# A language-model tower on one core: a loop over sequences written out, ScalarE's rounding moved by one tile, decay sums moved by one block, a bias product over 128 rows

## What was changed

The loop over the first seven sequences is replaced by seven copies of its body on all five engines, so that waits count against constants. On ScalarE the rounding of a tile runs one tile later, and the copy for the output projection (oT_split) stands ahead of the squares; in q_phase the matching transpose on TensorE stands behind the output projection. The four small decay sums stand behind block 5 instead of block 4 of the q and k blocks. The bias of the token layer, a product over 64 rows of which two are not zero, becomes one over 128 rows of which two are not zero.

```diff
-        bias_r = sb("bias_r", [64, D], f16)
-        sw_rows = sb("sw_rows", [64, P], f16)
+        bias_r = sb("bias_r", [P, D], f16)
+        sw_rows = sb("sw_rows", [P, P], f16)
...
-            with sp.Fori(0, NB - 1) as b:
+            for b in range(NB - 1):
...
-            with pool.Fori(0, NB - 1) as b:
+            for b in range(NB - 1):
...
                 if prev:
                     on_transpose(b, p3)
-                    yq_transpose(b, p2)
                     pe.wait_ge(h_ok, tiles(b, c0 + 2))
                 v_proj(b, c0 + 1)
                 if prev:
                     pe.wait_ge(st32_ok, states(b, c0))
                     out_proj(b, p3, dcs)
+                    yq_transpose(b, p2)
...
                 qk_proj(b, c0, 4)
+                qk_proj(b, c0, 5)
                 sums(b, c0)
-                qk_proj(b, c0, 5)
...
-            with pe.Fori(0, NB - 1) as b:
+            for b in range(NB - 1):
...
                 if prev:
                     oT_split(b, c0 - 1)
+                    round_y(b, c0 - 2)
+                v_split(b, c0 + 1)
+                if prev:
                     xqT_copy(b, c0 - 2)
-                v_split(b, c0 + 1)
...
+                    if t >= 1:
+                        oT_split(b, c - 1)
                     if nxt and t >= 1:
                         mean_square(b, n - 1)
-                    if t >= 1:
-                        oT_split(b, c - 1)
+                    if t >= 2:
+                        round_y(b, c - 2)
...
-                    if t >= 1:
-                        round_y(b, c - 1)
...
-            with act.Fori(0, NB - 1) as b:
+            for b in range(NB - 1):
...
-            with dve.Fori(0, NB - 1) as b:
+            for b in range(NB - 1):
```

## What the kernel has to compute

```python
# 1. token layer: unigram and two hashed n-gram rows, concatenated (1536 wide)
out = concat @ W + b                                   # 1536 x 512, bias b
h = out * rsqrt(mean(out * out) + 1e-6) * norm_w
# 2. linear attention with scalar decay, 4 heads of 128, on n = layernorm(h)
q, k, v = silu(n @ Wq), silu(n @ Wk), n @ Wv
ld = log_sigmoid(n @ Wf)                               # one decay per token and head
cum = cumsum(ld)                                       # in a chunk
o = (mask * (q k^T) * exp(cum_i - cum_j)) v + (q * exp(cum)) S
S = S * exp(tot) + (k * exp(tot - cum))^T v            # state to the next chunk
h = h + (o * rsqrt(mean(o * o) + 1e-6) * norm_w) @ Wo
# 3. ternary-weight layer on y = layernorm(h)
x_q = clip(round(y / beta), -127, 127);  beta = max(|y|) / 127
h = h + (x_q @ w_q^T) * alpha * beta
```

## The kernel as it stood

| | before |
|---|---|
| time, median of 3 runs | 1744.84 us (1743.23 to 1745.08) |
| the profiled execution: its time, its span | 1745.49 us, 1743.7 us |
| TensorE busy | 1580.4 us (91%) |
| VectorE busy | 1222.5 us (70%) |
| ScalarE busy | 886.7 us (51%) |
| GpSimd busy | 724.5 us (42%) |
| first and second activation of round_y, in a_phase | 0.81 and 0.72 us |
| squares of the token layer on ScalarE (mean_square, L941) | 0.58 us and 0.19 us for the sum |
| starts of successive TensorE products of 128x512 | 0.22 us apart |
| granted TensorE clock, 740 to 751 us; 756.0 to 757.5; 757.5 to 759.0; 759.0 to 760.5 | 1.00; 0.50; 0.50; 0.96 |
| instruction queues (q8 and q14) | 1.62 and 0.38 MB, for 30252 instructions |

### One profiled run, no edit

How to read it: one execution, slowest core, us unless ns; L and a number is a source line. 1 busy time by engine, 2 the same in 40 slices (tenths; PEclk the granted TensorE clock), 3 DMA queues, 4 the chain that set the end, 5 groups by cost and what they waited for, 6 DMA issues and landing times.

```text
span 1743.7 us, 30252 instructions
## 1 busy us (share of the span) xinstructions
PE 1580.4 (91%) x10213; PEld 843.0 (48%) x10213; DVE 1222.5 (70%) x2108; ACT 886.7 (51%) x1871; POOL 724.5 (42%) x1028
## 2 busy tenths in 40 slices
PE   5789999899998999989989899989989899999986
PEld 3345455454554545445444455545445454545543
DVE  5578676686866768667786767757687586867755
ACT  3254454555554555454544446545454554545554
POOL 4326163360724516155360634507254261734423
PEclk9899999999999999999999999999999999999998
DMA  7526254351624416254361534515254251544010
GB/s 263 142 52 160 49 158 109 105 149 35 173 73 132 130 59 165 49 141 123 94 155 41 154 96 119 142 50 152 73 139 122 89 141 46 164 102 120 15 37 24
DMA packets 145233, 189.39 MB, mean 109 GB/s; under 512 B 11904, under 2 KB 104384, under 8 KB 145088
## 3 DMA queue, kind: packets, MB, share of 16 engines
q1 hardware_dynamic: 129672, 137.04, 27.9%
q0 software_dynamic: 15360, 50.34, 11.5%
q10 hardware_dynamic: 56, 0.00, 0.0%
HBM read 123.25 MB, written 64.09 MB: 107 GB/s over the span
## 4 chain that ended last, share of the span: by engine, by line
PE 40%; DVE 25%; ACT 14%; issue 13%; DMA 5%; POOL 1%; SPq 0%; DVEq 0%; POOLq 0%; ACTq 0%
DVE catB L1156 5%; DVE catT L1161 3%; PE mmc L265 3%; PE mmc L266 3%; PE mmc L267 3%; PE mma L265 3%; PE mma L266 3%; PE mma L267 3%; PE sco L265 2%; PE mmb L265 2%; PE sco L266 2%; PE sco L267 2%; PE mmb L266 2%; PE mmb L267 2%; DVE bst L1167 2%
## 5 line engine op out<-in xcount | busy, mean ns | idle before, releaser
L465 POOL TENSOR_SCALAR_AFFINE_SELECT dec<-dec 128x512 f32<-128x512 f32 x64 | 44.1, 689 | 516.0 <-ACT dec L986 515.4
L1156 DVE STREAM_TRANSPOSE catB<-catq 128x512 f32<-128x512 f32 x180 | 198.4, 1102 | 1.5 <-DMA catq<-cat_scr 1.5
L1161 DVE SCALAR_TENSOR_TENSOR catT<-catB,catT 128x512 f16<-128x512 f32 x180 | 164.9, 916 | 29.4 <-ACT catT L937 29.4
L265 PE MATMUL mma<-wt,catT 128*128 128x512 f16 x384 | 150.2, 391 | 4.9 <-DVE catT L1152 2.1
L937 ACT ACTIVATE catT<-catB 128x512 f16<-128x512 f32 x180 | 111.8, 621 | 81.8 <-DVE catB L1156 81.8
L266 PE MATMUL mma<-wt,catT 128*128 128x512 f16 x384 | 149.2, 389 | 0.0
L267 PE MATMUL mma<-wt,catT 128*128 128x512 f16 x384 | 148.6, 387 | 0.0
L265 PE MATMUL mmc<-wt,catT 128*128 128x512 f16 x384 | 146.3, 381 | 2.1 <-DVE catT L1152 2.1
L266 PE MATMUL mmc<-wt,catT 128*128 128x512 f16 x384 | 146.4, 381 | 0.0
L267 PE MATMUL mmc<-wt,catT 128*128 128x512 f16 x384 | 146.2, 381 | 0.0
L420 POOL DMA_INDIRECT cat<-n_L_tok_ngram_table_dram,idx_now x128 | 124.4, 972 | 35.4 <-issue 31.2
(11 more groups left out here) (346 smaller groups left out, 4782.1 us busy)
## 6 DMA issues: line engine op xcount, KB each, us to landing
cat_scr<-cat SPq DMA_DIRECT2D x60, 768.0 KB, 3.3
catq<-cat_scr SPq DMA_DIRECT2D x240, 192.0 KB, 5.4
cumb<-cum_scr SPq DMA_DIRECT2D x64, 256.0 KB, 3.9
out_dram<-obuf SPq DMA_DIRECT2D x64, 256.0 KB, 2.0
k32T<-in_L_tok_W_dram SPq DMA_DIRECT2D x8, 256.0 KB, 6.6
cat<-n_L_tok_ngram_table_dram,idx_now POOLq DMA_INDIRECT x128, 6.2
vs<-in_L_tok_W_dram SPq DMA_DIRECT2D x4, 256.0 KB, 8.1
cat<-L_tok_unigram_table_dram,idx_now POOLq DMA_INDIRECT x64, 5.5
```

What stands on the lines that cost most here:

```text
L265: nc.tensor.matmul(mm, act_hi, w_hi_, start=first, stop=False)
L1156: V.transpose(catB_slot(c, g).rearrange("p (q m i) -> p m q i", q=KD, m=4), catq[:, c % 2, :, g, :].rearrange("p m (j q) -> p m q j", q=KD ...
L1161: V.scalar_tensor_tensor(catT[:, g, 1, :], catB_slot(c, g), SW, catT[:, g, 0, :], ALU.mult, ALU.subtract).then_inc(cat_lo[g], 1)
```

## A guess before measuring

The prediction took TensorE, busy for 91% of the span, as the bound. Gains of 37 + 37 + 12 + 3 = 89 us, less some 9, gave 80 us and 1665 us, between 1640 and 1700.

## On the chip

New time over old: 0.9537, so faster.

The changed kernel takes 1663.32 us (median of 4 runs, 1662.69 to 1663.47) against 1744.03 us of the kernel before: a ratio of 0.9537, 95% interval 0.952 to 0.9553, or 80.7 us less. The time was forecast at 1665 us.

A forecast was written before the change was run, and what follows sets the result against it.

The forecast's parts named there:

- The rounding: Third tile of the 15 groups: with ScalarE's copy first, VectorE goes on at once; 30 us waits plus about 7 half clock.
- The loop: Sequence edges: written out, VectorE starts about 3.8 us earlier, plus 1.5 us half clock; seven edges at 5.3 us, 37 us.
- The bias: Gaps ahead of and behind the token layer's bias product on TensorE vanish: 0.2 us on 64 products, 12 us.
- The sums: TensorE's 15.8 us wait at the decay sums: only 3 us gained, since TensorE will wait at the scores instead.
- 9 us for chains on VectorE: Deduction of some 9 us from the summed gains, for VectorE chains nearly as long as TensorE's.
- Slower by late fetch of the written-out code: Issue wait of 6 us in each of 16 phases, against 80 gained, gives 1761 us; chance of slower 0.04.

## Looking back

### Why the prediction was right, and where its terms were off

The kernel went from 1744.03 to 1663.32 us. Put in one after the other, the parts are worth 47.8 us (the rounding, 1743.9 to 1696.1), 26.9 us (the loop, to 1669.25), 4.2 us (the bias product, to 1665.1) and 1.8 us (the sums, to 1663.3). The main cause is the order of ScalarE's instructions; the loop's back edge on VectorE is second. The forecast of 1665 us came out. The mechanisms of the rounding, the loop and the sums held, and that of the bias product held only where TensorE sets the pace. The four terms (37, 37, 12 and 3 us, less 9) were off by up to 11 us, in both directions, so that their sum hit within 2 us is luck: what the rounding gave beyond its term made up for the loop and the bias.

- **The rounding: forecast 37 us, measured 47.8 us.** The step said that TensorE's wait for oT in the third tile of a group comes from ScalarE, which rounds the last tile and squares the token layer before it copies for oT. It does: with that order alone changed (and the matching transpose on TensorE with it), the wait fell from 44.6 to 9.1 us and VectorE's own wait for ScalarE's copy from 55.8 to 7.7 us. What the step did not name is that ScalarE was itself waiting: in a third tile of the kernel before it stood idle 2.13 us ahead of the rounding, until VectorE had the scale of that tile, and the copy, which VectorE needed, stood behind that wait and began 3.83 us after the transposes that it reads (0.67 us with the order changed). The term was mis-sized. It counted 30 us of waiting, where 35.5 us went. It counted 7 us for the half clock, where the granted clock, summed over the span, fell short of full speed by 41.8 us in the kernel before (0.976 of 1743.7 us) and by 31.5 us with the order changed (0.981 of 1693.0 us), or 10.3 us less. By this estimate the last 2 us of the 47.8 are not settled.

- **The loop: forecast 37 us, measured 26.9 to 28.0 us.** The step said that VectorE, not the mask, holds up the new iteration. The sequencer's rows of the kernel before show it, VectorE first and ScalarE second (instruction, count, duration ns min/median/max, when):

```profile
L1504 DVEq COMPARE_BRANCH  x1: 63/63/63, 749.0 to 749.0; - x1
L1504 DVEq FUSED_REGOPS  x1: 63/63/63, 753.3 to 753.3; - x1
```

```profile
L1122 ACTq COMPARE_BRANCH  x1: 45/45/45, 747.7 to 747.7; - x1
L1122 ACTq FUSED_REGOPS  x1: 50/50/50, 748.0 to 748.0; - x1
```

  The branch itself is short, but VectorE's first instruction at its target comes 4.3 us later and ScalarE's 0.3 us later. The branch is also late: it stands behind VectorE's wait for the stores of finished tiles, which puts it 1.6 us after the end of VectorE's last instruction of the iteration. TensorE's branch took 3.4 us in the same place (a COMPARE_BRANCH of 3359 ns at 740.6 us), but its engine had matmuls queued and stood still for 0.33 us only. Between two of its branches the trace has 382 instructions on VectorE and 1420 in TensorE's queue of weight loads; ScalarE has 320, GpSimd 225, and the last two engines lost nothing that shows. This fits the Trainium skill, Runtime: NRT & Kernel Launch, section Instruction fetch mechanics, which says that a taken branch to a place outside the two pages of instructions at hand waits for a fetch; the page gives no time for it, and that a fetch is what takes the 4.3 us is not shown by any run here. With VectorE's loop alone written out the kernel took 1725.23 us, 18.7 us less, so VectorE's loop is two thirds of the 28.0 us that writing out all five loops gave.

  Three sizes in the step were off. It counted seven edges, and there are six: the wait for pT has 7 entries in the list, but VectorE's idle time has 6, since the last pass falls through to the eighth sequence. It counted 5.3 us for an edge: with the loop alone written out, the stretch across an edge, from the last tile of a sequence to the second of the next, went from 55.66 to 48.91 us, so 6.8 us for each of six, 41 us. And it took the gain at the edge as the gain of the kernel: the tile right behind the edge went from 14.79 to 17.1 us (mean of those six), which gives 14 us back. In those six tiles VectorE waits 7.5 us for the DMA that brings the token rows back from memory, and did not wait for it there before; what makes up the other half of the 14 us is not settled. The forecast's 9 us for chains on VectorE stood in for this.

- **The bias: forecast 12 us, measured 4.2 us.** The local saving was as read: the product and the one behind it start 0.21 and 0.22 us apart from their neighbours instead of 0.31 and 0.32 us, 0.2 us on 64 products or some 13 us. The Trainium skill, TensorEngine Tiling (Array Packing), section Key Properties, says that a change of the tiling mode drains TensorE; these two gaps of 0.1 us agree with it. But the term assumed that TensorE sets the pace behind each bias product. When it was added to rounding and loop, TensorE's waits for oT and xnT grew by 3.6 and 2.6 us: in the tiles that VectorE paces TensorE only arrives earlier at its next wait. The stretches that TensorE paces lost 0.2 us each (17.55 to 17.35 us from a group's last tile to the next phase). Where VectorE sets the pace one stretch gave back what the one before it had saved: q_phase with the first tile went from 49.07 to 48.86 us, and the next tile from 16.75 to 16.96 us, 65.82 us together in both. The 4.2 us are the difference of two medians of four runs whose intervals overlap in part.

- **The sums: forecast 3 us, measured 1.8 us (not clear of noise), but 9.1 us alone.** The step said that the wait for ldp would return at the scores, because ScalarE and VectorE pace the late blocks. It did: ldp fell from 15.8 us to nothing and the wait for qT rose from 6.7 us to 23.2 us in the changed kernel; with the sums put back it was 8.5 us, and the kernel took 1665.1 us. Alone the sums gave more, and VectorE's idle time at the six edges shrank from 37.2 to 30.0 us with them; with the loop written out there are no such edges left to gain at.

- **Slower by late fetch of the written-out code: did not happen.** The changed kernel shows no issue wait on VectorE above 0.2 us. The trace has 28775 instructions against 30252, and the instruction queues carried 1.83 MB against 2.00 MB, so the longer program did not fetch more.

As a whole, TensorE's waits fell by 47.9 us (159.2 to 111.3), the full speed not granted by 25.5 us (41.8 to 16.2), and the gaps around the bias by about 13 us: 86 us, against 82.1 us of the spans. The sum is an estimate and somewhat too high, since TensorE is waiting in part of the time at half clock. By it some quarter of the gain is clock: with the waits of 2 us and more gone from the loop's stretches, every 200 us window from 120 to 1520 us of the changed kernel shows a granted clock of 1.00, where the kernel before shows 0.97 to 0.99.

### What to carry to other kernels

Price a stall by the stretch that holds it and by the one behind it: a stall hides other latencies (here a DMA round trip), and these come due when it goes. In an in-order engine put the copy that another engine waits for ahead of work that nobody needs yet; here a rounding that waited for another engine, and a square, ahead of one copy were worth more than the branches of five loops. Here a branch cost where its engine had nothing queued (4.3 us on VectorE) and not where it had (3.4 us on TensorE, 0.33 us of standing still), so look at the loop's last wait and at the first instruction of the target on each engine before writing out all of them.

### What the hardware showed that was not expected

- The taken branch cost 4.3 us to its target on VectorE and 0.3 us on ScalarE in the same kernel, with 382 and 320 instructions between two branches in the trace. Whether this length is what makes the difference was not tried.
- A wait of 2.06 us on TensorE was followed by a stretch from 676 to 681 us at a mean granted clock of 0.66, which is 1.7 us of full speed not granted, so the cost of such a wait can nearly double. The length of the wait alone does not decide it: of the eight waits of 2.06 to 2.08 us for oT in the kernel before, five were followed by half clock (those that ended at 151, 465, 676, 1097 and 1308 us) and three were not (255, 886 and 1517 us; the clock is 1.00 from 883 to 893 us).
